# First stage of an adaLN, selective scan and stream mixing layer: other order of weight loads, convolutions, roundings and small products

**Profile.** One profiled execution on the slowest core, in us unless ns is written; L12 is line 12 of the kernel. 1 busy time (PEld: TensorE's weight loads), 2 busy tenths in 40 slices (PEclk: granted clock), 3 DMA queues, 4 the chain that ended last, 5 costly groups with the idle time before them and its releaser, 6 DMA issues. The chain is left out here.

```text
span 621.2 us, 6637 instructions; the slowest of 8 cores (614.3 to 621.2 us)
## 1 busy us (share of the span) xinstructions
PE 482.2 (78%) x1934; PEld 302.2 (49%) x1934; DVE 505.4 (81%) x1129; ACT 344.5 (55%) x566; POOL 407.5 (66%) x179
## 2 busy tenths in 40 slices
PE   2599699999799797999599896887768999450026
PEld 0377477775556454555455563344334445340015
DVE  4696753432899698899899999999988987499997
ACT  2322322225889899789989788888654421230003
POOL 0645523300999797798799897999999990097000
PEclk9999799999799798999799998999889999675559
DMA  7997613201423332137426675366114530000001
GB/s 209 336 333 187 222 42 101 69 0 52 145 93 86 80 91 68 42 113 236 169 82 223 221 238 194 134 198 192 45 45 140 169 104 1 0 2 1 1 1 69
DMA packets 25384, 73.50 MB, mean 118 GB/s; under 512 B 4019, under 2 KB 4659, under 8 KB 24260
## 3 DMA queue, kind: packets, MB, share of 16 engines
q1 hardware_dynamic: 25348, 73.07, 37.0%
HBM read 71.98 MB, written 1.08 MB: 118 GB/s over the span
## 5 line engine op out<-in xcount | busy, mean ns | idle before, releaser
L953 POOL TENSOR_TENSOR vy<-u_sb,bbc 128x1024 f32<-128x1024 f32 x128 | 301.3, 2387 | 63.9 <-DVE u_sb L1079 37.3
L1089 DVE TENSOR_TENSOR_SCAN hring<-bank_pair,vy 128x512 f32<-128x512 f32 x256 | 292.8, 1205 | 21.4 <-POOL vy L953 8.9
L794 ACT ACTIVATE bank_pair<-dt_sb,alog 128x512 f32<-128x512 f32 x256 | 176.3, 689 | 57.9 <-DVE hring L1089 56.1
L512 PE MATMUL bank<-tmp,idn 128*128 128x512 f32 x220 | 112.6, 637 | 2.9 <-DVE zth L1106 2.2
L498 PE MATMUL bank<-idn,hring 128*128 128x128 f32 x512 | 73.5, 290 | 43.5 <-DVE hring L1089 43.4
L403 PE MATMUL bank<-hT_part,w_parts 128*128 128x512 f32 x384 | 99.7, 416 | 4.2 <-POOL hT_part L912 3.7
L498 PEld LDWEIGHTS bank<-idn,hring 128*128 128x128 f32 x512 | 60.9, 148 | 79.9 <-DVE hring L1089 73.2
L403 PEld LDWEIGHTS bank<-hT_part,w_parts 128*128 128x128 f32 x384 | 73.6, 194 | 27.6 <-issue 6.1
L770 ACT ACTIVATE tmp<-bank,ccm 128x512 f32<-128x512 f32 x110 | 74.2, 675 | 3.6 <-PE bank L498 3.6
L905 POOL TENSOR_TENSOR w_parts<-wring,w_parts 128x1024 fp32r<-128x1024 f32 x16 | 38.5, 2415 | 56.5 <-DVE w_parts L1024 36.6
L581 PE MATMUL bank<-wring,z_sb 128*128 128x512 f32 x128 | 59.0, 609 | 1.6 <-DMA wring<-in_w_out 1.6
(11 more groups left out here) (156 smaller groups left out, 530.9 us busy)
## 6 DMA issues: line engine op xcount, KB each, us to landing
wring<-in_w_in SPq DMA_DIRECT2D x32, 512.0 KB, 4.7
wring<-in_w_mod SPq DMA_DIRECT2D x32, 512.0 KB, 6.1
bbc<-b_rows SPq DMA_DIRECT2D x63, 256.0 KB, 3.6
dt_sb<-in_w_mod_cols SPq DMA_DIRECT2D x8, 1024.0 KB, 14.1
wring<-in_w_out SPq DMA_DIRECT2D x16, 512.0 KB, 4.3
vy<-in_x SPq DMA_DIRECT2D x4, 512.0 KB, 8.5
u_sb<-in_x SPq DMA_DIRECT2D x1, 1024.0 KB, 11.9
z_sb<-in_x_proj SPq DMA_DIRECT2D x1, 768.0 KB
```

What stands on the lines that cost most here:

```text
L512: pe.matmul(ps[2 + tt][:], idn[:], weighed(step, tt), start=(n == 0), stop=(n == N - 1 or step == PE_SUMS - 1)).then_inc(s["acc_done"], 1)
L794: act.activation(ps[6 + i % 2][:], dt_sb[:, kt, :], ACT.Exp, scale=alog[:, kt, n:n + 1]).then_inc(s["da_ready"], 1)
L953: pool.tensor_tensor(vy[:, i % VR:i % VR + 2], u_sb[:, kt % UR:kt % UR + 2], b, ALU.mult).then_inc(s["v_ready"], 1)
L1089: dve.tensor_tensor_scan(hring[:, i % HR], ps[6 + i % 2][:], vslot(i), 0.0, ALU.mult, ALU.add).then_inc(s["scan_done"], 1)
```

**Timings so far.**

| what | value |
|---|---|
| time, median of 3 runs | 625.02 us (623.63 to 625.03) |
| profiled execution, span of the slowest core (core 0) | 621.2 us |
| spans of the other cores | 614.3 to 618.4 us |
| VectorE busy | 505.4 us (81%) |
| TensorE busy | 482.2 us (78%) |
| GpSimd busy | 407.5 us (66%) |
| ScalarE busy | 344.5 us (55%) |
| DMA | 73.50 MB, mean 118 GB/s |

**Reference program.**

```python
h = _layernorm(x, axis=-1) * (1 + ca) + sa
proj = h @ in_proj_w                       # (.., 1024) @ (1024, 4096)
x, z = jnp.split(proj, 2, axis=-1)
xc = conv_b[None, :, None]
for k in range(K):                         # K = 4
    xc = xc + conv_w[None, :, k:k + 1] * xp[:, :, k:k + Lq]
xc = jax.nn.silu(xc)
ssm_p = jnp.einsum('bdl,ed->ble', xc, x_proj_w)       # E = 96
dt_r, Bm, Cm = rmsnorm of the three parts of ssm_p
dt = jax.nn.softplus(jnp.einsum('blr,dr->bdl', dt_r, dt_proj_w) + dt_bias)
ys = _selective_scan(xc, dt, A, Bm, Cm)
...                                        # gate, output projection, second half with 50 Sinkhorn turns
```

**Change tried.** Weight tile 6 is loaded directly behind tile 5, then `xpw`, then tiles 7 and 8, and only then the other five constants; `xpw` has a semaphore of its own, and those who read the other constants wait for them. VectorE does the taps of tiles 0 to 3 each ahead of rounding weight tiles 6 to 9, and no longer behind. TensorE does no small product behind tile 4, one behind tile 5, and two each behind tiles 6, 7 and 8; before it did two each behind tiles 4 and 5 and one behind every later tile. From tile 9 on the order is that of before.

```diff
+SSM_AFTER = {4: (), 5: (0,), 6: (1, 2), 7: (3, 4), 8: (5, 6), **{kt: (kt - 2,) for kt in range(9, KD)}}
...
             for k in range(4, KH):
                 load_mod_cols(k)
-            for i in range(HEAD, HEAD + EXTRA):
+            for i in range(HEAD, HEAD + EXTRA + 1):
                 load_w(i)
-            later = [(xpw, x_proj), (dpw[:], dt_proj), (dtb[:], dt_bias), (dsc[:], D_param), (lnw[:], ln_w), (avg[:], averages)]
+            sp.dma_start(xpw, x_proj).then_inc(s["xpw_in"], 16)
+            for i in range(HEAD + EXTRA + 1, HEAD + EXTRA + 3):
+                load_w(i)
+            later = [(dpw[:], dt_proj), (dtb[:], dt_bias), (dsc[:], D_param), (lnw[:], ln_w), (avg[:], averages)]
             for dst, src in later:
                 sp.dma_start(dst, src).then_inc(s["later_in"], 16)
-            for i in range(HEAD + EXTRA, KD):
+            for i in range(HEAD + EXTRA + 3, KD):
                 load_w(i)
...
                 if kt == 0:
-                    pe.wait_ge(s["later_in"], 16 * 6)
+                    pe.wait_ge(s["xpw_in"], 16)
...
             for kt in range(HEAD, KD):
                 for k in range(KH):
                     project_x(kt, k)
-                if kt >= HEAD + 2:
-                    ssm(kt - 2)
-                else:
-                    ssm(2 * (kt - HEAD))
-                    ssm(2 * (kt - HEAD) + 1)
+                for i in SSM_AFTER[kt]:
+                    ssm(i)
             ssm(KD - 2)
...
             pe.wait_ge(s["ssq_done"], 1)
+            pe.wait_ge(s["later_in"], 16 * 5)
...
             act.preload_act_table_set("softplus")
+            act.wait_ge(s["later_in"], 16 * 5)
...
             for kt in range(KD):
-                if kt < HEAD:
-                    high_w(HEAD + EXTRA + kt)
-                elif HEAD + EXTRA <= kt < KD - HEAD:
+                if HEAD + EXTRA <= kt < KD - HEAD:
                     high_w(HEAD + kt)
                 for q in range(1, K):
...
                     else:
                         ins.then_inc(s["conv_done"], 1)
+                if kt < HEAD:
+                    high_w(HEAD + EXTRA + kt)
 
             dve.wait_ge(s["rstd_rms"], 1)
+            dve.wait_ge(s["later_in"], 16 * 5)
```

More of the change, by code:

```diff
@@ L195, in build @@
         c_ps = pair[:].rearrange("p a t -> p (a t)")
-        names = """early_in conv_in later_in row_spread row_copied ffn_in x_in0 x_in1 x_in2 x_in3 modw_in0 modw_in1 modw_in2 modw_in3 w_in0 w_in1 w_in2
+        names = """xpw_in early_in conv_in later_in row_spread row_copied ffn_in x_in0 x_in1 x_in2 x_in3 modw_in0 modw_in1 modw_in2 modw_in3 w_in0 w_in1 w_in2
             w_in3 w_in4 out_used c_spread silu_c rates gate_exp var_ready rstd_ready xn_done xn_turned hT_done modc_done
```

**Predicted.** TensorE's program order was taken as the bound through the x projection. About 6.7 us between tiles plus nearly 2 of clock gave 8.5 on core 0, 2.7 on core 6, 6 to 7 overall: 618.7 us, range 616.3 to 622.3.

**After the run.** The kernel now needs 0.89% less time.

The kernel after takes 619.68 us (median of 19 runs) against 625.01 us of the kernel before in the same comparison. The ratio is 0.9911, 95% interval 0.9882 to 0.994: about 5.6 us (3.8 to 7.4) less. Ratios, and means over several executions, leave out those in which the cores of a die ran slow at a lower granted clock; the medians do not. The profiled execution has a span of 617.3 us on its slowest core, which is now core 6, where it was 621.2 us on core 0. The slowest core differs from execution to execution, so the mean is the steadier figure: the mean of the eight spans goes from 617.4 to 612.9 us.

What follows compares the result with a forecast made beforehand.

Steps and rivals of the forecast that it cites:

- tile 5 follows tile 4 at once: On TensorE in the x projection: tile 5 starts directly behind tile 4, about 6.7 of 7.24 us between them go on core 0.
- roundings behind convolutions cost nothing: On VectorE: no new limit, since a convolution of 2.31 us and a rounding of 0.69 fit into a tile's 5.7 us.
- the fall of the clock would only move: Rival: clock falls at small and dt products before the scans instead, scan loop loses some microseconds; 626 us, slower given 0.03.
- the hole came from weight tile 6's late load: Between tiles 4 and 5 on TensorE: two small products wait for convolutions VectorE held back 4.10 us for that load.
- The work that returns: The two small products moved from between tiles 4 and 5 on TensorE still cost about 0.5 us at full clock.
- the forecast's 8.5 us for core 0: Core 0's total gain: about 6.7 us between tiles 4 and 5, plus nearly 2 us from the clock.
- The clock: Behind the idle gap on core 0, about 4 us of projection ran at 0.50; nearly 2 us return if it stays up.
- The forecast for the slowest core: Core 6 loses only 2.7 us and ends near 613.6, core 0 near 613; the slowest core decides the time.

**Why the prediction was right in direction and size, and wrong in three of its terms.**

**The main cause.** TensorE works in program order, and two small products (with `xpw`) that needed the convolutions of tiles 0 and 1 stood ahead of the projection of tile 5. On every core TensorE idled before them, 2.6 to 5.1 us, and on seven of eight its granted clock then fell to 0.50 for some microseconds. With these products behind tile 5 and later, and nothing else changed, the stretch from the last block of tiles 0 to 3 to the scaling of `nrm` took 88.2 us on all eight cores, as with the whole change, against 91.5 to 95.9 us before (mean 93.5), and the mean of the eight spans fell from 615.7 to 611.6 us. With the whole change the part from there to the end was the same in the mean (470.5 and 470.4 us), and the kernel went from 625.01 to 619.68 us, a ratio of 0.9911 (0.9882 to 0.994). In the Trainium skill, "TensorE: Matmul & The Clock Gate", section "Step-by-step: what each phase is for", matmuls stay in program order and only weight loads are pulled ahead; the trace agrees, as tile 5's parts were ready (GpSimd ended its low part at 58.4 us) and its products began at 69.03 us. The row of GpSimd on core 0 of the kernel before, with the low parts of tiles 4 and 5:

```profile
53.13 5.25 POOL L905 TENSOR_TENSOR w_parts<-wring,w_parts 128x1024 fp32r<-128x1024 f32 x2
```

The 5.3 us of the mean core, by the two traces: 3.2 us were recorded waits. 1.4 us I put down to the lowered clock: it is what each core took beyond core 6, whose clock stayed at 1.00, after subtracting each core's waits (0 on core 6, 1.2 to 1.5 on five cores, 1.9 and 2.6 on the two worst). The last 0.75 us is on core 6 too (91.5 - 2.6 - 88.2). It seems to go with the two stops: a small product runs its full 1.10 us when TensorE stops behind it, and the next work follows it after 0.90 us when it doesn't. The rest of it was not measured.

**The forecast that tile 5 follows tile 4 at once: right.** 60 products in one row, on all cores, and no new wait for a convolution up to the scaling of `nrm`. That roundings behind convolutions cost nothing was right as well. The rival that the fall of the clock would only move did not come: the granted clock was 1.00 on every core from 56 to 135 us.

**The forecast that the hole came from weight tile 6's late load: wrong for most of it.** VectorE waited 4.10 us for the tile on core 0, from 0.5 to 3.0 us on six others and not at all on core 7, and only the first product's wait went with that: 2.5 us on core 0, under 0.2 us on four cores. The second product waited 2.6 us on every core, whatever the load did. Convolutions follow one another every 3.68 us on VectorE and ScalarE, and a small product takes 1.10 us, which leaves 2.58. I read one core's longest wait as the cause of both. With loads and VectorE's order changed alone, 0.67 to 0.73 us of the second wait was left, since the convolutions then ran ahead of tile 4's end.

The rounding of weight tile 6 itself also stood ahead of the convolutions. On the four cores with no recorded first wait the taps of tile 0 began 5.6 us after the start of the stage, whether VectorE had waited 1.2 us for the load or not at all; after the change they began at 3.4. What stood between, beside that wait, was the rounding, which took 1.14 to 2.22 us there and 0.69 us on the other four cores. Core 7 of the kernel before, with no wait for the load:

```profile
54.05 5.25 POOL L905 TENSOR_TENSOR w_parts<-wring,w_parts 128x1024 fp32r<-128x1024 f32 x2
57.64 2.22 DVE L1024 CAST w_parts<-wring 128x1024 fp32r<-128x1024 f32 x1
59.78 2.30 DVE L1061 SCALAR_TENSOR_TENSOR tmp<-bank,cw,tmp 128x511 f32<-128x511 f32 x3
```

On each of these four cores the rounding began beside GpSimd's operations on two weight tiles and ended 0.55 to 0.56 us after them (59.86 against 59.30 here). On the other four it began behind them (on core 4 0.1 us ahead of their end). That GpSimd's work stretched it is argued from these rows; no run tried it.

**The work that returns: mis-sized.** The forecast gave the two moved products 0.5 us. A tile with one small product behind it takes 6.31 us from start to start (67.44 to 73.75 on core 0 after) and one with two takes 7.21 (73.75 to 80.96), so each is 0.90 us, and two are 1.8. With 1.8 in place of 0.5 the forecast's 8.5 us for core 0 would be 7.2, and core 0 won 7.8 in the stage. The 0.6 us that this lacks is near the 0.75 us above, which goes with the stops and which the forecast left out.

**The clock: right.** Nearly 2 us was forecast for core 0, and its share by the balance above is 1.9. The rows bear it out: tile 5, from its start to the next small product, took 7.52 us on core 0 and 5.87 on core 6. Core 0, then core 6, of the kernel before:

```profile
69.03 7.69 PE L403 MATMUL bank<-hT_part,w_parts 128*128 128x512 f32 x24
76.55 1.88 PE L412 MATMUL bank_pair<-xc_sb,z_sb 128*96 128x512 f32 x4
...
65.45 6.03 PE L403 MATMUL bank<-hT_part,w_parts 128*128 128x512 f32 x24
71.32 2.06 PE L412 MATMUL bank_pair<-xc_sb,z_sb 128*96 128x512 f32 x4
```

Filling the 2.6 us of idle time ahead of the second product with ten useless products, 2.4 us at 0.24 each, kept the clock at 1.00 on seven cores and shortened the stage there to between 91.5 and 91.8 us, from the 93.0 us typical of before. On the eighth core the first product had waited 1.86 us, ahead of the filling, and the clock fell. The Trainium skill, "TensorE: Matmul & The Clock Gate", section "What's actually happening", has the clock gate at half rate by default and released by recent activity of TensorE; this case's records show those two levels, 0.50 behind the hole on seven cores and 1.00 on all where it was gone.

**The forecast for the slowest core: wrong core, nearly the right time.** Core 6 was to win 2.7 us in the stage; it won 3.3. But it still ended at 617.3 us, not 613.6, since in that execution it came to the stage 3.1 us later than before (55.71 against 52.59 us) and took 1.2 us longer behind it. Core 0 was to end near 613 us and ended at 610.0: 7.8 us less in the stage and 3.8 us less behind it, with a start 0.4 us later. Neither of these differences outside the stage was forecast, and their causes are open. With the new loads and VectorE's new order, but TensorE's old one, the cores came to the stage between 51.9 and 54.3 us, which speaks against the new order of loads as the cause of core 6's late start. That the whole time still came near the forecast is in part luck, since it was worked out from two single cores whose spans missed by 3 and 4 us: it fell by 0.9% where 1.0% was forecast (618.7 us, and 619.68 measured).

**Open.** Whether the loads and VectorE's order add anything on top of TensorE's order: on the stage they add less than 0.1 us, and the whole time with TensorE's order alone had a ratio of 0.9941 (0.9882 to 1.0001), too wide to tell. The mean of the eight spans gives no sign of it: 611.6 us with TensorE's order alone, 612.7 over fifteen executions of the whole change, in different comparisons. Which of the two, loads or VectorE's order, shortened the wait in the kernel with both was not tried; by the rows of core 7 the order on VectorE has a part of its own.

**What to carry to other kernels.**

When an engine that works in program order stands idle before a small operation that needs a slow chain, first move the operation behind a piece of work that is already ready; that needs no faster chain, and made 2.6 to 5.1 us of idle time vanish here. Read the wait on every core before naming its cause: here the part that differed between cores (0 to 2.5 us) went with the load, and the part that was the same on all (2.6 us) was the chain's own pace. Look at the length of the operations in the chain too: one rounding took 0.69 us on four cores and up to 2.22 on the others. Count the moved work at its start-to-start cost, and add the clock that an idle stretch takes from the work behind it.

**What the runs showed of the hardware.**

An idle stretch of the same 2.6 us ahead of the second product had different prices: core 6 kept a granted clock of 1.00, and four other cores with the same recorded wait, to 0.2 us, lost 1.3 to 1.5 us more, with the clock at 0.50 behind it. On seven of eight cores useless products in the gap were cheaper than the gap.

With all eight cores at dense products from 56 to 135 us, the granted clock was 1.00 on each of them, in one profiled execution of the kernel after and one with TensorE's order alone. The Trainium skill, "TensorE: Matmul & The Clock Gate", section "Seeing it yourself", states that a limiter takes a die to 13/16 of the clock once three of its cores run dense matmuls; on none of the sixteen cores of these two executions do these 79 us show it, and for them the measurement decides. Executions without a profile are not covered by this.

The rounding of weight tile 6 on VectorE took 0.69 us on four cores and 1.14 to 2.22 us on the four where it began well ahead of the end of GpSimd's operations on two weight tiles; there it ended 0.55 to 0.56 us after them.
